# Flamingo gated block: shared weights prepared through six banks, the first up product issued after seven of nine units, tokens loaded ahead of the last raw rows

## The chip, the cores and the metric

One core of one Trainium2 chip runs one program. The metric is the device time of one execution in microseconds (us). The core's engines are TensorE (PE, with its weight loads shown as PEld), VectorE (DVE), ScalarE (ACT), GpSimd (POOL) and SyncE (SP), which here only issues transfers.

## What is computed

4096 tokens of width 256 (64 sequences of 64) pass a cross-attention block and then a feed-forward block:

```
x = x + tanh(g_xattn) * attention(layernorm(x), ctx)     # 16 heads, 4 key/value heads, RMS norm on q and k
xf = layernorm(x)
y = sum over the 2 chosen of 8 experts of p_e * (silu(xf W1_e) * (xf W2_e)) Wp_e        # hidden width 176
y = y + sigmoid(xf wg) * ((silu(xf fc1.T) * (xf fc2.T)) proj.T)                         # shared, hidden width 704
x = x + tanh(g_ffn) * y
```

Matrix products are made of three products of high and low parts (high x high, high x low, low x high), so every weight is needed as a high part and a low part, and the feed-forward weights must be transposed first.

## The kernel before, in words

The program has two blocks, one after the other. `attention_pass` walks over 32 tiles of 128 tokens. It stores the residual `x1`, the normalised tokens `x2` and their transposed high and low parts (`x2h`, `x2l`) to DRAM. `ffn_pass` (from line 911) then does four things in PE's order: it prepares the shared weights; it runs groups 0 to 3 of eight groups of 512 tokens through the shared network (line 1731); it runs 36 pairs of blocks of expert-sorted tokens (line 1796); it runs groups 4 to 7, which also add the expert results (line 1799).

**Preparation.** The list `prep` (lines 1028 and 1029) has nine units. Units 0 to 5 are the six chunks of fc1 and fc2 (128 hidden rows each, the last 64); units 6 to 8 are pairs of chunks of the output projection. For each unit PE turns four pieces into one PSUM bank (lines 1623 to 1644), ACT copies the bank into the high part (line 1286), and DVE subtracts that from the bank to give the low part (line 1419), releasing `prep_low`. Unit n uses bank n % 4, so from unit 4 on PE waits for the low part of the unit four before it. The first four fc chunks were loaded into `raw_fc` during the attention pass. Chunks 4 and 5 reuse the slots of chunks 0 and 1: `load_fc` (line 1150) waits for those to be turned. The projection's rows are one transfer (line 1173). Between its low parts DVE does the routing's picks (`picks`, line 1402), whose last step releases `hits_ready`.

**The first group.** After unit 8 PE waits for all nine low parts (line 1645) and then runs `group(0)`: for each hidden chunk c an `up` product of 12 matmuls into two PSUM results (banks 0 and 1 for even c, 2 and 3 for odd c), and two chunks later `down` (banks 4 and 5). Behind `up(0, 0)` stands `count_hits` (line 1648), which writes banks 6 and 7 for the routing. ACT takes the silu (line 1305), DVE the product `hid` (line 1557). In group 0 DVE also computes the routing (`routing`, line 1498) in steps tied to the chunks; its last step for the tokens releases `slots_ready` (line 1489).

**The sorted copy.** When `slots_ready` is there, POOL scatters every tile of `x2` twice into `sorted_x` (64 indirect transfers, line 1264) from four row buffers that SP refills (line 1170), and the expert stage begins when the last has landed (SP waits at line 1193, then loads pairs at line 1197).

**SP's order at the change** (lines 1173 to 1189): projection rows; fc chunks 4 and 5; wait for the attention's stores; tokens of group 0 (`load_tokens`, `xg_h` and `xg_l`); residual rows of group 0; wait until the six fc units are turned; experts 0 and 1 (eight transfers into `raw_fc`); four row tiles; expert projections (two transfers); tokens of group 1; residual rows of group 1.

Of the kernel before, what the change touches and what calls it, by code (L numbers as in the profile page):

```python
# [27 lines left out]
P = 128  # L28
# [18 lines left out]
SH_CHUNKS = -(-F_SHARED // P)  # L47
# [6 lines left out]
def wait_for(eng, sem, value):  # L54

    if not isinstance(value, int) or value > 0:
        eng.wait_ge(sem, value)
# [853 lines left out]
def ffn_pass(nc, ins, kept, scratch, out):  # L911
# [18 lines left out]
    with ExitStack() as es:  # L930
# [94 lines left out]
        y_in = kept["y_in"]  # L1025


        prep = [("fc", c) for c in range(SH_CHUNKS)]
        prep += [("proj", (c, c + 1)) for c in range(0, SH_CHUNKS, 2)]


        ex_prep = [(e, kind) for e in range(NE) for kind in range(KC + 1)]
# [23 lines left out]
        def prep_views(n, low):  # L1056

            kind, c = prep[n]
            bank = ps[:, n % 4, :]
            if kind == "fc":  # L1060
                dst = (w12_h, w12_l)[low]
                if c == FULL:
                    return [(bank[:, 0:KC * P].rearrange("p (k f) -> p k f", k=KC), dst[:, c, 0:KC, :])]
                return [(bank.rearrange("p (m f) -> p m f", m=2 * KC), dst[:, c, :, :])]
            dst = (wp_h, wp_l)[low]
            views = []
            for i, m in enumerate(c):
                if m < FULL:
                    views.append((bank[:, i * C:(i + 1) * C], dst[:, m, :]))
                else:  # L1070
                    tail = bank[0:HALF, i * C:(i + 1) * C]
                    views.append((tail, dst[HALF:P, m, :] if low else dst[0:HALF, m, :]))
                    if not low:
                        views.append((tail, dst[HALF:P, m, :]))
            return views
# [88 lines left out]
        @block.sync  # L1164
        def _(sp):
            def load_rows(t):

                if t >= XR:
                    sp.wait_ge(xrow_out[t % XR], t // XR * 32)
                sp.dma_start(xrow[:, t % XR, :], x2_dram[t * P:(t + 1) * P, :]).then_inc(xrow_in[t % XR], 16)  # L1170


            sp.dma_start(raw_sp, ins["shared_proj"].rearrange("(k p) f -> p k f", p=P)).then_inc(sp_in, 16)
            for c in range(RAW, SH_CHUNKS):
                load_fc(sp, c)
            attention_stored(sp)
            load_tokens(sp, 0)
            load_job(sp, 0)
            sp.wait_ge(prep_turned, SH_CHUNKS)
            fetch_expert(sp, 0)  # L1180
            fetch_expert(sp, 1)
            for t in range(XR):
                load_rows(t)
            for kc in range(KC):
                sp.dma_start(raw_ep[:, kc, :].rearrange("p (e f) -> p e f", e=NE),
                             ins["expert_proj"][:, kc * P:(kc + 1) * P, :].rearrange("e p f -> p e f")
                             ).then_inc(ep_in, 16)
            load_tokens(sp, 1)
            load_job(sp, 1)
            for t in range(XR, T):  # L1190
                load_rows(t)
            for i in range(XR):
                sp.wait_ge(xrow_out[i], len(range(i, T, XR)) * 32)

            def load_pair(row, half):

                sp.dma_start(xb[:, half, :, :], sorted_x[bass.ds(row, 2 * P), :].rearrange(
                    "(b p) c -> p b c", p=P)).then_inc(xb_in[half], 16)

            sp.wait_ge(ex_turned, len(ex_prep))  # L1200
            for half in range(2):
                load_pair(half * 2 * P, half)

            def step(k, q, m):
                if there(m, -2):
                    wait_for(sp, xb_turned, m + 1)
                    load_pair(m * 2 * P + 4 * P, q % 2)
                if isinstance(m, int) and m == 1:
                    store_job(sp, BEFORE - 1)
                if isinstance(m, int) and m == PAIRS - 2:  # L1210
                    load_tokens(sp, BEFORE + 1)
                if there(m, 3):
                    sp.wait_ge(b_taken, m - 2)
                    sp.dma_start(sorted_y[bass.ds(m * 2 * P - 6 * P, 2 * P), :].rearrange("(b p) c -> p b c", p=P),
                                 yb_sb[:, (q + 1) % 2, :, :]).then_inc(b_out[(q + 1) % 2], 16)

            for m in range(4):
                step(m // 2, m % 2, m)
            with sp.Fori(2, PAIRS // 2 - 1) as k:
                for q in range(2):  # L1220
                    step(k, q, k * 2 + q)
            for m in range(PAIRS - 2, PAIRS + 3):
                step(m // 2, m % 2, m)
            last = len(jobs) - 1
            for j in range(BEFORE + 1, BEFORE + 4):
                load_job(sp, j)
            for j in range(BEFORE, last - 1):
                n = jobs[j][0]
                if BEFORE <= n < NG - 2:
                    load_tokens(sp, n + 2)  # L1230
                store_job(sp, j)
                if j + 4 <= last:
                    load_job(sp, j + 4)
            for j, half in ((last - 1, 0), (last, 0), (last, 1), (last - 1, 1)):
                store_half(sp, j, half)
            for buf in range(4):
                sp.wait_ge(xy_out[buf], 16 * sum(2 if j >= last - 1 else 1 for j in range(len(jobs)) if jobs[j][3] == buf))
# [382 lines left out]

        @block.tensor
        def _(pe):
            for n, (kind, c) in enumerate(prep):
                if n >= 4:
                    pe.wait_ge(prep_low, n - 3)
                if n == 0:
                    pe.wait_ge(kept["raw_fc_in"], RAW * 32)
                if kind == "fc":
                    if c >= RAW:
                        pe.wait_ge(fc_in[c % RAW], c // RAW * 32)  # L1630
                    r = rows_of(c)
                    for m in range(2 * KC):
                        f, kc = m // KC, m % KC
                        at_ = m * P if c < FULL else kc * P + f * HALF
                        ins_ = pe.transpose(ps[:, n % 4, at_:at_ + r], raw_fc[0:r, c % RAW, f, kc * P:(kc + 1) * P],
                                            ident[0:r, 0:r])
                else:
                    pe.wait_ge(sp_in, 16)
                    for i, m in enumerate(c):
                        r = rows_of(m)  # L1640
                        for kc in range(KC):
                            at_ = i * C + kc * P
                            ins_ = pe.transpose(ps[0:r, n % 4, at_:at_ + P], raw_sp[:, kc, m * P:m * P + r], ident[:, :])
                ins_.then_inc(prep_turned, 1)
            pe.wait_ge(prep_low, len(prep))
            pe.wait_ge(zeroed, 4)

            def count_hits():

# [6 lines left out]
            def up(n, c, parts=(0, 1)):  # L1656

                m = n * SH_CHUNKS + c
                if c == 0 and 0 in parts:
                    pe.wait_ge(xg_in[n % 2], (n // 2 + 1) * 32)  # L1660
                wait_for(pe, h_done, m - 1)
                for f, done in enumerate((h1_done, h2_done) if c < FULL else (h2_done,)):
                    if f not in parts:
                        continue
                    for kc in range(KC):
                        ins_ = three_products(pe, ps[:, 2 * (c % 2) + f, :], w12_h[:, c, f * KC + kc, :],
                                              w12_l[:, c, f * KC + kc, :], xg_h[:, n % 2, kc, :], xg_l[:, n % 2, kc, :],
                                              kc == 0, kc == KC - 1)
                    ins_.then_inc(done, 1)
# [45 lines left out]
            def group(n):  # L1715
                for c in range(SH_CHUNKS):
                    up(n, c, (1,) if (n, c) == (BEFORE, 0) else (0, 1))
                    if (n, c) == (0, 0):
                        count_hits()
                    for m in beside.get((n, c), ()):  # L1720
                        turn_expert(m)
                    if c == 0 and n not in (0, BEFORE):
                        down(n - 1, SH_CHUNKS - 2)
                        down(n - 1, SH_CHUNKS - 1)
                    if c >= 2:
                        down(n, c - 2)
                if n == NG - 1:
                    down(n, SH_CHUNKS - 2)
                    down(n, SH_CHUNKS - 1)
# [130 lines left out]
```

## Time and profile before

| | us |
|---|---|
| median of 3 runs | 1128.15 |
| lowest, highest | 1127.71, 1128.84 |
| the profiled execution | 1127.39 |
| its span (first to last instruction) | 1125.7 |

| engine | busy us | share of the span |
|---|---|---|
| PE | 1081.6 | 96% |
| PEld | 956.2 | 85% |
| DVE | 829.9 | 74% |
| ACT | 680.3 | 60% |
| POOL | 687.4 | 61% |

The profiled execution lies 0.76 us under the median of the runs; the time that is around its span is 1.7 us. TensorE's granted clock is 1.00 (2.4 GHz) in nearly all 40 slices of the page; it falls to 0.6 and 0.8 in the two slices between 731.7 and 788 us, the change of pass. There DMA is also at its busiest of the middle of the kernel.

### The profile page before, as it was taken

Reading aid. Unit: us, or ns where it says so; the run is one execution under the profiler, and the core shown is the slowest. Engines: PE = TensorE matmul, PEld = TensorE weight load, DVE = VectorE, ACT = ScalarE, POOL = GpSimd, SP = SyncE. Lnnn points to the kernel's source line nnn. Section 1 sums busy time; section 2 is a strip of 40 time slices with the busy share of each in tenths; the row PEclk is TensorE's granted clock in tenths of the full one; section 3 lists DMA queues with packets and bytes.
Section 4 is the critical chain, followed back from the end, with each engine's and each line's share of the span. In section 5 each row is a group of like instructions: output and inputs, shape, how many; then the busy total and the mean of one; then the engine's idle time right before and its main releaser. Section 6 shows DMA issues by size and latency. Waiting matters only on the chain. (4 is left out here: it accounts for less than half of the span.)

```text
span 1125.7 us, 27463 instructions
## 1 busy us (share of the span) xinstructions
PE 1081.6 (96%) x8498; PEld 956.2 (85%) x8499; DVE 829.9 (74%) x1725; ACT 680.3 (60%) x2327; POOL 687.4 (61%) x881
## 2 busy tenths in 40 slices
PE   4899999999999999999999999878999999999997
PEld 3798888889888888888888889767887899998886
DVE  6878878887888788888878887746554666653767
ACT  4767776777677667767775776632344455554322
POOL 4777877777778777777787787731776000003775
PEclk9899999999999999999999999968999999999999
DMA  8111221121112111211211121035677344445664
GB/s 280 58 45 49 63 64 48 43 79 45 48 43 82 44 48 56 68 47 44 65 59 48 43 84 60 25 125 170 210 259 245 122 132 130 135 135 173 211 208 147
DMA packets 104113, 113.72 MB, mean 101 GB/s; under 512 B 10234, under 2 KB 90499, under 8 KB 104067
## 3 DMA queue, kind: packets, MB, share of 16 engines
q1 hardware_dynamic: 90626, 87.89, 24.6%
q0 software_dynamic: 6144, 16.79, 4.5%
q10 hardware_dynamic: 7296, 8.46, 2.4%
q8 instruction: 26, 0.43, 0.1%
q14 instruction: 21, 0.16, 0.0%
HBM read 62.76 MB, written 50.33 MB: 100 GB/s over the span
## 5 line engine op out<-in xcount | busy, mean ns | idle before, releaser
L416 ACT ACTIVATE sq_junk<-qk 128x128 bf16<-128x128 f32 x640 | 188.9, 298 | 52.8 <-DVE qk L577 52.8
L1272 POOL DMA_INDIRECT ex_all<-sorted_y,slot x64 | 67.0, 1046 | 176.7 <-DMA sorted_y<-raw_p 157.5
L361 POOL TENSOR_TENSOR rnorm<-meansq,neg_half 128x4 f32<-128x4 f32 x160 | 161.8, 1011 | 12.5
L62 PE MATMUL yb<-wo_h,ot_h 128*128 128x256 f32 x512 | 155.1, 303 | 0.0
L64 PE MATMUL yb<-wo_h,ot_l 128*128 128x256 f32 x512 | 144.6, 282 | 0.0
L63 PE MATMUL yb<-wo_l,ot_h 128*128 128x256 f32 x512 | 144.3, 282 | 0.0
L366 POOL TENSOR_TENSOR qk<-qk,rnorm 128x512 f32<-128x512 f32 x128 | 135.6, 1060 | 10.1
L562 DVE TENSOR_TENSOR qt_l<-turn,qt_h 128x512 f16<-128x512 f32 x128 | 85.6, 689 | 63.4 <-ACT qt_h L519 63.1
L416 ACT ACTIVATION_READ_ACCUMULATOR sq_junk<-qk 128x1 f32 x640 | 121.1, 189 | 0.0
L577 DVE TENSOR_TENSOR qk<-work,bias 128x512 f32<-128x512 f32 x160 | 106.0, 679 | 15.6 <-PE work L64 15.6
L343 POOL TENSOR_TENSOR probs<-probs,row_max 128x512 f32<-128x512 f32 x64 | 67.0, 1047 | 82.6 <-DVE row_max L601 82.6
L62 PE MATMUL work<-wq_h,xc_h 128*128 128x512 f32 x256 | 104.2, 407 | 3.6 <-DVE wq_l L538 3.6
L431 ACT ACTIVATE probs<-probs 128x512 f32<-128x512 f32 x64 | 40.0, 626 | 109.6 <-POOL probs L343 109.6
L350 POOL TENSOR_TENSOR probs<-probs,row_inv 128x512 f32<-128x512 f32 x64 | 69.0, 1078 | 55.4 <-DVE row_inv L586 55.3
L63 PE MATMUL work<-wq_l,xc_h 128*128 128x512 f32 x256 | 101.1, 395 | 0.0
L64 PE MATMUL work<-wq_h,xc_l 128*128 128x512 f32 x256 | 101.0, 395 | 0.0
L780 PE MATMUL turn<-ident,qk 128*128 128x128 f32 x640 | 96.8, 282 | 3.3 <-DVE xc_l L557 2.0
L62 PEld LDWEIGHTS yb<-wo_h,ot_h 128*128 128x128 f32 x512 | 97.5, 190 | 0.8 <-issue 0.5
L63 PEld LDWEIGHTS yb<-wo_l,ot_h 128*128 128x128 f32 x512 | 97.7, 191 | 0.0
L64 PEld LDWEIGHTS yb<-wo_h,ot_l 128*128 128x128 f32 x512 | 97.1, 190 | 0.0
L1305 ACT ACTIVATE act_s<-ps 128x512 f32<-128x512 f32 (+1 forms) x48 | 28.7, 598 | 109.6 <-PE ps L64 109.5
L519 ACT ACTIVATE qt_h<-turn 128x512 f16<-128x512 f32 x128 | 73.1, 595 | 36.0 <-PE turn L780 35.9
(221 smaller groups left out, 3450.0 us busy)
## 6 DMA issues: line engine op xcount, KB each, us to landing
sorted_x<-zeros SPq DMA_DIRECT2D x32, 288.0 KB, 2.7
raw_p<-sorted_x SPq DMA_DIRECT2D x36, 256.0 KB, 2.7
sorted_y<-raw_p SPq DMA_DIRECT2D x36, 256.0 KB, 2.2
xt<-in_x_dram SPq DMA_DIRECT2D x32, 128.0 KB, 2.1
ct<-in_ctx_dram SPq DMA_DIRECT2D x32, 128.0 KB, 2.2
xr<-in_x_dram SPq DMA_DIRECT2D x32, 128.0 KB, 2.0
x_scratch<-x SPq DMA_DIRECT2D x32, 128.0 KB, 1.7
x_scratch<-xn SPq DMA_DIRECT2D x32, 128.0 KB, 1.8
```

Source lines behind the costliest of these rows:

```text
L62: eng.matmul(out, stat_hi, mov_hi, start=first, stop=False)
L63: eng.matmul(out, stat_hi, mov_lo, start=False, stop=False)
L64: return eng.matmul(out, stat_lo, mov_hi, start=False, stop=last)
L343: pool.tensor_tensor(probs[:, heads, :], probs[:, heads, :], row_max[:, heads].unsqueeze(2).broadcast_to([P, Q8, SEQ]), ALU.subtract).then ...
L350: pool.tensor_tensor(probs[:, heads, :], probs[:, heads, :], row_inv[:, heads].unsqueeze(2).broadcast_to([P, Q8, SEQ]), ALU.mult).then_inc ...
L361: pool.tensor_tensor(rnorm[:, s], meansq[:, s], neg_half[:, s], ALU.pow).then_inc(rn_ready, 1)
L366: pool.tensor_tensor(part, part, rnorm[:, s].unsqueeze(2).broadcast_to([P, 4, HD]), ALU.mult).then_inc(normed, 1)
L416: ins_ = act.activation(sq_junk[:, col:col + HD], qk[:, col:col + HD], ACT.Square, scale=1.0 / QK_GAIN, accum_out=sumsq[:, 4 * j + h:4 * j ...
L519: act.activation(qt_h[:, :, 4 * j:4 * j + 4, :], turn[:, 1 - j % 2, :].rearrange("p (h b n) -> p b h n", h=4, b=2), ACT.Copy).then_inc(qk_ ...
L562: dve.tensor_tensor(qt_l[:, :, 4 * j:4 * j + 4, :], turn[:, 1 - j % 2, :].rearrange("p (h b n) -> p b h n", h=4, b=2), qt_h[:, :, 4 * j:4 ...
L577: dve.tensor_tensor(dst, work[:, bank_of[j], :], bias[:, col:col + BANK], ALU.add).then_inc(proj_taken, 1)
L780: ins_ = pe.transpose(turn[:, bank, i * P:i * P + P], qk[:, col + i * HD:col + (i + 1) * HD], ident[:, :])
```

## The change

`BANKS = 6` and banks 2 to 7 take the place of four banks 0 to 3. The units are reordered: fc chunks 0 to 3, then the three projection units, then fc chunks 4 and 5. PE turns seven units, issues `up(0, 0)` (banks 0 and 1) with a wait for the first low part alone, then turns the last two units, then waits for six low parts and issues `count_hits`; `up(0, 1)` waits for all nine. SP waits for the attention's stores and loads the tokens of group 0 before fc chunks 4 and 5, and it waits for nine turned units, not six, before experts 0 and 1.

```diff
-        prep = [("fc", c) for c in range(SH_CHUNKS)]
+        prep = [("fc", c) for c in range(RAW)]
         prep += [("proj", (c, c + 1)) for c in range(0, SH_CHUNKS, 2)]
+        prep += [("fc", c) for c in range(RAW, SH_CHUNKS)]
+        BANKS = 6
+        prep_bank = lambda n: 2 + n % BANKS
...
-            bank = ps[:, n % 4, :]
+            bank = ps[:, prep_bank(n), :]
...
             sp.dma_start(raw_sp, ins["shared_proj"].rearrange("(k p) f -> p k f", p=P)).then_inc(sp_in, 16)
+            attention_stored(sp)
+            load_tokens(sp, 0)
             for c in range(RAW, SH_CHUNKS):
                 load_fc(sp, c)
-            attention_stored(sp)
-            load_tokens(sp, 0)
             load_job(sp, 0)
-            sp.wait_ge(prep_turned, SH_CHUNKS)
+            sp.wait_ge(prep_turned, len(prep))
...
-            for n, (kind, c) in enumerate(prep):
-                if n >= 4:
-                    pe.wait_ge(prep_low, n - 3)
+            def turn_shared(n):
+
+                kind, c = prep[n]
+                if n >= BANKS:
+                    pe.wait_ge(prep_low, n - BANKS + 1)
...
                 ins_.then_inc(prep_turned, 1)
-            pe.wait_ge(prep_low, len(prep))
-            pe.wait_ge(zeroed, 4)
+
+            FIRST_UP = RAW + SH_CHUNKS // 2
+            for n in range(FIRST_UP):
+                turn_shared(n)
...
                     pe.wait_ge(xg_in[n % 2], (n // 2 + 1) * 32)
+                if n == 0:
+                    pe.wait_ge(prep_low, 1 if c == 0 else len(prep))
...
                     if (n, c) == (0, 0):
+                        for i in range(FIRST_UP, len(prep)):
+                            turn_shared(i)
+                        pe.wait_ge(prep_low, BANKS)
+                        pe.wait_ge(zeroed, 3)
                         count_hits()
```

## Rows read from the trace of the kernel before

**Rows 1.** Windows: us, busy time of PE, PEld, DVE, ACT, POOL, clock, DMA
```profile
760.00:790.00 30.00, 27.05 (x130) 22.38 (x129) 21.12 (x51) 9.83 (x18) 4.39 (x4) 0.83 0.53 166
790.00:878.00 88.00, 87.17 (x494) 71.03 (x492) 43.73 (x87) 36.25 (x77) 58.91 (x60) 1.00 0.71 231
```

**Rows 2.** Timeline of PE: start, us, line, out<-in, count, idle before and releaser
```profile
750.98 3.65 PE L1635 MATMUL ps<-ident,raw_fc 128*128 128x128 f32 x16 [1.72 <-PEq L78]
756.22 1.71 PE L1635 MATMUL ps<-ident,raw_fc 128*128 128x128 f32 x8 [1.60 <-DVE w_l L1419]
757.86 1.12 PE L1643 MATMUL ps<-ident,raw_p 128*128 128x128 f32 x4
...
764.46 0.79 PE L62 MATMUL ps<-xg_h,w_h 128*128 128x512 f32 x1 [2.54 <-DVE wp_l L1419]
...
769.74 0.68 PE L1653 MATMUL ps<-work,ones 128*128 128x256 f32 x2
...
770.51 0.58 PE L62 MATMUL ps<-xg_h,w_h 128*128 128x512 f32 x1
```

**Rows 3.** Timeline of SP's queue: start, us to issue, line, transfer
```profile
752.09 2.02 SPq L1154 DMA_DIRECT2D raw_fc<-in_L_ffn_shared_fc_dram  x4
754.29 0.44 SPq L1118 DMA_DIRECT2D xg_h<-x2h_scratch  x1
754.78 0.47 SPq L1118 DMA_DIRECT2D xg_l<-x2l_scratch  x1
...
757.96 0.34 SPq L1159 DMA_DIRECT2D raw_fc<-in_L_ffn_expert_fc_dram  x1
...
766.85 0.60 SPq L1118 DMA_DIRECT2D xg_l<-x2l_scratch  x1
```

**Rows 4.** DMA issues of these rows, projection rows first: size, us to landing
```profile
raw_p<-n_L_ffn_shared_proj_dram SPq DMA_DIRECT2D x1, 704.0 KB, 4.4
raw_fc<-in_L_ffn_shared_fc_dram SPq DMA_DIRECT2D x2, 128.0 KB, 3.4
xg_l<-x2l_scratch SPq DMA_DIRECT2D x1, 512.0 KB, 5.9
xg_l<-x2l_scratch SPq DMA_DIRECT2D x1, 512.0 KB, 7.1
```

**Rows 5.** Timeline of ACT around the last units and the first silu
```profile
757.35 1.00 ACT L1286 ACTIVATE w_h<-ps 128x512 fp32r<-128x512 f32 x2 [1.99 <-PE ps L1635]
...
763.00 1.28 ACT L1305 ACT_TABLE_LOAD   x1
767.42 0.60 ACT L1305 ACTIVATE act_s<-ps 128x512 f32<-128x512 f32 x1 [3.13 <-PE ps L64]
```

**Rows 6.** Timeline of DVE: a last low part, the first two hid products, slots
```profile
761.90 0.41 DVE L1419 TENSOR_TENSOR w_l<-ps,w_h 128x256 fp32r<-128x256 f32 x1
...
769.98 0.69 DVE L1557 TENSOR_TENSOR hid<-ps,act_s 128x512 f32<-128x512 f32 x1 [5.58 <-PE ps L64]
...
773.72 0.69 DVE L1557 TENSOR_TENSOR hid<-ps,act_s 128x512 f32<-128x512 f32 x1 [1.48 <-PE ps L64]
...
784.01 0.19 DVE L1489 CAST slot<-slot_f 128x64 uint32<-128x64 f32 x1
```

**Rows 7.** Windows where the granted clock changes (columns as in Rows 1)
```profile
739.00:740.00 1.00, 1.00 (x10) 1.00 (x9) 0.65 (x2) 0.00 (x0) 0.00 (x0) 0.90 0.02 8
749.50:750.00 0.50, 0.00 (x0) 0.00 (x0) 0.00 (x0) 0.00 (x0) 0.00 (x0) 0.50 0.80 264
769.50:770.00 0.50, 0.50 (x3) 0.40 (x2) 0.02 (x1) 0.00 (x0) 0.00 (x0) 0.58 1.19 321
```

**Rows 8.** Timeline: the last scatter on POOL, the first expert work of PE
```profile
872.06 0.96 POOL L1264 DMA_INDIRECT sorted_x<-xrow,slot  x1 [0.30 <-issue]
878.66 0.66 PE L1753 MATMUL ps<-ident,raw_p 128*128 128x128 f32 x4 [1.39 <-DMA raw_p<-sorted_x]
```

**Rows 9.** Timeline of PE: the first up product of group 1
```profile
788.79 0.40 PE L62 MATMUL ps<-xg_h,w_h 128*128 128x512 f32 x1
```

More of the change, by code:

```diff
@@ L1634, in _ @@
                         at_ = m * P if c < FULL else kc * P + f * HALF
-                        ins_ = pe.transpose(ps[:, n % 4, at_:at_ + r], raw_fc[0:r, c % RAW, f, kc * P:(kc + 1) * P],
+                        ins_ = pe.transpose(ps[:, prep_bank(n), at_:at_ + r], raw_fc[0:r, c % RAW, f, kc * P:(kc + 1) * P],
                                             ident[0:r, 0:r])
@@ L1642, in _ @@
                             at_ = i * C + kc * P
-                            ins_ = pe.transpose(ps[0:r, n % 4, at_:at_ + P], raw_sp[:, kc, m * P:m * P + r], ident[:, :])
+                            ins_ = pe.transpose(ps[0:r, prep_bank(n), at_:at_ + P], raw_sp[:, kc, m * P:m * P + r],
+                                                ident[:, :])
                 ins_.then_inc(prep_turned, 1)
-            pe.wait_ge(prep_low, len(prep))
-            pe.wait_ge(zeroed, 4)
+            FIRST_UP = RAW + SH_CHUNKS // 2
+            for n in range(FIRST_UP):
+                turn_shared(n)
             def count_hits():
```

## The prediction

> **What bounds the kernel now.** I read the table of engines first: PE is busy 96% of the span, so a change pays only where PE idles or runs slowly. The 40 slices put that place between 732 and 788 us, where the clock digits are 6 and 8. The windows confirm it: from 790 to 878 PE is busy 87.17 of 88 us at full clock, but from 760 to 790 only 27.05 of 30, at a mean clock of 0.83 [rows 1]. The timeline of PE shows what happens there [rows 2]. Sixteen turns end at 754.63. PE then waits until 756.22; the row names a DVE low part, but the raw rows of chunk 4 are the later releaser: issued from 752.09 and 3.4 us under way [rows 3, 4]. Nine turned units end at 761.92, and PE waits 2.54 us for the last low part before the first up product at 764.46. That product takes 5.28 us (764.46 to 769.74), since the clock is at 0.50 (1.2 GHz); the next product starts at 770.51, at 1.00. The clock fell by 749.5, after a nearly idle stretch from 744 on, and rose at about 769.9, so 5.4 us after the dense run began [rows 7]. One earlier rise, at 739.1, came some 6 us after dense work began near 733.
>
> Two later places decide whether a gain here arrives. The routing on DVE runs through group 0 and ends at 784.2 with the slots [rows 6]; POOL scatters from then until 873.0, and PE's first expert work waits 1.39 us for the rows sorted so [rows 8]. So the expert stage is at present started by the scatter, not by PE: the gain at the end of the kernel is what the slots gain, plus nothing for PE.
>
> **The change, step by step**, on the time axis of the profiled execution.
>
> Tokens. The attention's last store was issued at 750.0 and landed after 2.0 us, so SP's wait ends at about 752.1, when it issued the first raw rows before [rows 3]. The tokens then go out at 752.1 and 752.6 instead of 754.29 and 754.78, 2.2 us earlier. Landing took 5.9 us for the second one; the second such load of the kernel, in a deeper queue, took 7.1 [rows 4]. The bounds are so 758.5 and 759.7. I take 758.5, since the same projection rows are ahead of it and 0.4 MB of raw rows now stand behind it.
>
> Turns. Units 0 to 3 are as before. Unit 4 is now a projection unit and waits for its rows: issued at 750.93, 4.4 us, so 755.3 [rows 4]. With six banks no unit up to 5 waits for a low part, and unit 6 waits for the first only, there since 754.7. A unit takes 3.65 / 4 = 0.91 us at half clock [rows 2], so three end at 758.1. The first up product starts at the later of 758.1 and 758.5: **758.5** instead of 764.46.
>
> The product takes 5.28 us at half clock and ends at 763.8. The chunks 4 and 5 (issued near 753.1 to 754.9, at 3.4 us or the 5.9 of the tokens ahead of them) are there by 761, before PE asks: they cost no wait. Their eight turns took 1.71 us at half clock [rows 2]. From there on the clock matters. If it rises 5.4 us after 758.5, at 763.9, the turns take half, and end at 764.8; if it stays low, at 765.5. Behind the last turn come ACT's copy (about 0.4 of the 1.00 for a full and a half unit, rows 5), DVE's low part (0.41, rows 6) and some 0.1 between them, 0.95 in all. DVE's own queue is no hindrance: the nine low parts and the picks that kept it busy until 764.4 shrink by the two fc chunks that it now does last, so it is free at 763.4. The hit counts (0.77 at half clock, 769.74 to 770.51) fit beside this. So `up(0, 1)` starts at 765.8 (low clock: 766.4), against 770.51: PE gains **4.7** (4.1).
>
> Slots. ACT now has its table load of 1.28 us [rows 5] behind the last copy, so not before 765.3 + 1.28 = 766.6, where before it was hidden under the wait for the product. The silu (0.60) ends at 767.2, the `hid` product runs to 767.9, the counts and two of the additions (1.34) to 769.3; the second `hid` product starts then. Its PE work is ready at 765.8 + 3.2 = 769.0, by the 3.2 that lie between 770.51 and 773.72. Before, this second product started at 773.72, and from there to 784.2 DVE had no idle time, so this is the step that sets the slots: they gain 773.72 - 769.3 = **4.4** (3.7 at low clock). PE, waiting for the first `hid` at its third product (768.6) and for the first low part at 771.3, has 0.7 us or more to spare at both.
>
> SP's queue. Experts 0 and 1 (8 transfers), four row tiles, expert projections, tokens and residuals of group 1 now wait for nine turned units: 764.8 to 765.5 instead of 757.96. Group 1's second token transfer was issued 8.9 us after that release and took 7.1 [rows 3, 4], so it lands at 780.8 to 781.5. It is used at 788.79 before [rows 9], 784.1 now: 2.6 us of cover, no cost. The first row tiles are there by 773, the scatter asks at 780. Scatter and the transfers that ACT issues by group keep their places to each other within 0.3 us, so I cost the scatter's length at zero.
>
> Sum: 1127.39 - 4.4 = 1122.99 on the profiled execution, which lies 0.76 under the median of the runs; from that median, 1128.15 - 4.4 = **1123.8**.
>
> The table load is the place where a row leaves something open. The row shows 1.28 us and then 3.13 of idle time that ends with PE, so what ACT needs before the next activation is not seen: between 0 and 3.13 us more. I take 0, the row's own duration.
>
> The Trainium skill (ScalarE: Activation LUTs, "What ACT_TABLE_LOAD costs") gives about 1283 ns for the load, which agrees with this row, and a drain of about 1380 ns on top; an estimate from that page would put the slots at 3.1 instead of 4.4 us gained and the time at 1125.1.
>
> **The rivals.**
>
> The silu comes late (0.15). Something behind the table load, where before it was idle anyway, holds ACT. At the middle of the range, 1.5 us, the first `hid` product ends at 769.4, PE waits 0.8 us at its third product, and the slots gain 2.9: 1125.2. Against: no row shows a stop. For: no row excludes it. The page's drain named above is a case of it.
>
> The clock rises earlier (0.15). The turns from 755.3 on and the product behind them leave a gap of only 0.4 us, where before the same units were 0.3 to 2.5 us apart. If the rise follows the turns by 5.4 us, at 760.7, the rest of the product runs at full clock, `up(0, 1)` starts when DVE's low parts are through, at 764.5, and the gain is 5.9: 1122.3. Against: turns that filled 2/3 of 756 to 762 did not lift the clock.
>
> The tokens are later than the turns, or the clock is (0.14). With 7.1 us of landing the product starts at 759.7 and all behind it slips by 1.2: 1125.0. With a clock that stays low into `up(0, 1)` (half a product more, 1.4 us, on top of the 3.7): gain 2.3, 1125.9. In the limit the change does not do what it says: tokens landing after 764.5 leave nothing of it, 1128.2 (0.04); the 2.2 us by which they are issued earlier speak against it.
>
> Slower: the tokens of group 1 (0.03). Its queue on SP is held 7 us longer and then sends 17 transfers at once. It decides from a landing at 784.1; PE then waits for `up(1, 0)`, and everything behind it, the scatter's fetches too. To end 0.2% slower the landing must be at 790.9, 17 us after issue: 1130.5. The 7.1 of the row, in such a burst too, speaks against it; a burst that meets the scatter's first fetches speaks for it.
>
> **How the numbers follow.** The forecast has 0.49; the rivals 0.15, 0.15, 0.14, 0.04, 0.03. A difference under 0.2% (2.3 us) can't be told from no change here. The forecast, the early clock, the late silu and most of the late tokens are faster by more: 0.86. Within: 0.10. Slower: 0.04, the tokens of group 1 and what else a longer scatter could cost. The range takes in 1122.3 with half a microsecond of scatter in the executions and 1125.9: 1121.8 to 1126.1.
>
> **What would show it.** In the changed kernel's profile: the first product starts near 758.5 and names no DVE low part; three projection units stand behind the first sixteen turns from 755.3; eight turns of fc rows stand behind the product without a wait; the table load stands near 765.3 with the silu right behind it; `slot` is ready at 779.8; the first expert work is at 874.3 and still waits for the scattered rows. The prediction is wrong if the product starts after 760, if the clock is still at 0.50 at 766, if a gap longer than 0.1 us follows the table load, or if the 4.4 us of the slots are not found at the expert stage.

## The result, and the profile after

The changed kernel takes 1124.18 us (median of 7 runs, 1122.74 to 1125.09) against 1128.15 before (7 runs): a ratio of 0.9965, 95% interval 0.9954 to 0.9976. Repeated later on another occasion, beside other kernels, it gave 0.9975 (0.9964 to 0.9986). So it is 2.8 to 4.0 us faster, where 4.4 were forecast. The profiled execution took 1123.72 us, its span is 1122.0.

The timeline of PE, which answers to [rows 2]:

```profile
751.29 3.65 PE L1640 MATMUL ps<-ident,raw_fc 128*128 128x128 f32 x16 [1.32 <-PEq L78]
755.80 2.82 PE L1648 MATMUL ps<-ident,raw_p 128*128 128x128 f32 x12 [0.86 <-DMA raw_p<-n_L_ffn_shared_proj_dram]
759.74 0.79 PE L62 MATMUL ps<-xg_h,w_h 128*128 128x512 f32 x1 [1.12 <-DMA xg_l<-x2l_scratch]
...
764.26 0.99 PE L1640 MATMUL ps<-ident,raw_fc 128*128 128x128 f32 x8
765.18 0.70 PE L1661 MATMUL ps<-work,ones 128*128 128x256 f32 x2
765.71 0.59 PE L1662 MATMUL ps<-work,below 128*128 128x256 f32 x2
766.60 0.50 PE L62 MATMUL ps<-xg_h,w_h 128*128 128x512 f32 x1 [0.29 <-DVE w_l L1422]
...
784.78 0.40 PE L62 MATMUL ps<-xg_h,w_h 128*128 128x512 f32 x1
```

Read it from the brackets, PE's idle time and what ended it; a turn is a transpose of a piece of the weights, and the first row is the first of them. The waits for low parts ahead of the first product are gone, and two waits for transfers are in their place, 0.86 us for the projection rows and 1.12 for the low parts of the tokens. The first turn of this execution is 0.31 us later than that of before, since the attention pass took that much longer; so differences between executions are taken below from the first turn. The second product starts 15.31 us after it (766.60 - 751.29), where it was 19.53 before: 4.2 us gained.

SP's queue, with the landing of the token transfers from the list of DMA issues (compare [rows 3, 4]):

```profile
752.41 0.38 SPq L1121 DMA_DIRECT2D xg_h<-x2h_scratch  x1
752.84 0.47 SPq L1121 DMA_DIRECT2D xg_l<-x2l_scratch  x1
753.35 2.62 SPq L1157 DMA_DIRECT2D raw_fc<-in_L_ffn_shared_fc_dram  x4
...
765.28 0.33 SPq L1162 DMA_DIRECT2D raw_fc<-in_L_ffn_expert_fc_dram  x1
...
773.02 1.11 SPq L1121 DMA_DIRECT2D xg_l<-x2l_scratch  x1
```
```profile
xg_h<-x2h_scratch SPq DMA_DIRECT2D x1, 512.0 KB, 4.9
xg_l<-x2l_scratch SPq DMA_DIRECT2D x1, 512.0 KB, 6.9
...
xg_l<-x2l_scratch SPq DMA_DIRECT2D x1, 512.0 KB, 7.6
```

The low parts took 6.9 us to land and not 5.9. The tokens of group 1 (7.6, the last row) are there at 780.6 and used at 784.78, so 4.2 us of cover are left.

ACT and DVE, which answer to [rows 5, 6]:

```profile
764.89 0.87 ACT L1289 ACTIVATE w_h<-ps 128x512 fp32r<-128x512 f32 x2 [5.20 <-PE ps L1640]
765.78 1.28 ACT L1308 ACT_TABLE_LOAD   x1
767.08 0.60 ACT L1308 ACTIVATE act_s<-ps 128x512 f32<-128x512 f32 x1
```
```profile
765.52 1.02 DVE L1422 TENSOR_TENSOR w_l<-ps,w_h 128x512 fp32r<-128x512 f32 x2 [1.73 <-ACT w_h L1289]
767.78 0.69 DVE L1560 TENSOR_TENSOR hid<-ps,act_s 128x512 f32<-128x512 f32 x1 [1.24 <-ACT act_s L1308]
...
769.75 0.69 DVE L1560 TENSOR_TENSOR hid<-ps,act_s 128x512 f32<-128x512 f32 x1
...
780.05 0.20 DVE L1492 CAST slot<-slot_f 128x64 uint32<-128x64 f32 x1
```

The silu starts 0.02 us after the table load ends (765.78 + 1.28 = 767.06). The write of the slots starts at 780.05, 3.96 us earlier than before.

The clock, the last turn of expert weights and the start of the expert stage (windows, timeline of PE, SP's waits between 760 and 880 us; the waits' columns are total, count, longest):

```profile
763.00:763.50 0.50, 0.50 (x3) 0.40 (x2) 0.49 (x3) 0.00 (x0) 0.00 (x0) 0.68 0.00 0
```
```profile
871.31 0.66 PE L1721 MATMUL ps<-ident,raw_p 128*128 128x128 f32 x4
...
874.77 0.66 PE L1767 MATMUL ps<-ident,raw_p 128*128 128x128 f32 x4 [1.43 <-DMA raw_p<-sorted_x]
```
```profile
SPq L1196 <- DMA sorted_x<-xrow,slot: 7.9, 1, 7.9
...
SPq L1203 <- PE ps L1721: 3.7, 1, 3.7
```

The same in the kernel before, PE's last turn of expert weights and SP's wait for it:

```profile
875.24 0.65 PE L1711 MATMUL ps<-ident,raw_p 128*128 128x128 f32 x4
```
```profile
SPq L1200 <- PE ps L1711: 1.4, 1, 1.4
```

The clock rose near 763.3 (a mean of 0.68 in this window), 3.6 us after the product began, against 5.4 before. And the rows of SP speak against the prediction: after the last scattered rows have landed (L1196), SP waits 3.7 us more for PE's last turn of expert weights (L1203), and only then loads the first pair. PE's wait of 1.43 us is the landing of that load. In the kernel before the same wait is 1.4 us. In these two executions PE, not the scatter, starts the expert stage. From the second product to that last turn PE takes the same time in both, 104.71 us (871.31 - 766.60) and 104.73 (875.24 - 770.51), so what it gains ahead of the second product is still there at the expert stage.

### The profile page after: what moved, and what is told of

Its sections match the earlier page's. It is cut to its first block, busy times and chain, and to the rows that moved or that the text cites. A ratio compares the mean times of both kernels' runs of the same rounds, so it can differ in the third digit from the quotient of the medians.

```text
span 1122.0 us, 27466 instructions
## 1 busy us (share of the span) xinstructions
PE 1080.9 (96%) x8498; PEld 956.0 (85%) x8499; DVE 829.6 (74%) x1725; ACT 679.3 (61%) x2327; POOL 687.2 (61%) x881
## 4 chain that ended last, share of the span: by engine, by line
PE 92%; DVE 4%; DMA 2%; ACT 1%; issue 1%; SPq 0%; POOL 0%; POOLq 0%; DVEq 0%
PE work L62 9%; PE work L64 9%; PE work L63 9%; PE turn L780 7%; PE ps L62 6%; PE ps L63 6%; PE ps L64 6%; PE yb L62 6%; PE yb L64 5%; PE yb L63 5%; PE work L807 5%; PE turn L822 2%; PE ps L1693 2%; PE ps L1695 2%; PE ps L1698 2%; PE turn L751 2%
```

## The experiments

The theory after the result: what counts is when PE starts the second product; the gain comes from the product that PE runs while it used to wait; the tokens start that product; and the expert stage begins at the later of two ends, PE's last turn and the scatter. The main rival is the prediction's, that the scatter alone sets the expert stage. Ratios are to the kernel before, in the same rounds.

**1. Old order of transfers.** In the changed kernel, chunks 4 and 5 are loaded ahead of the tokens again.

```diff
-            attention_stored(sp)
-            load_tokens(sp, 0)
             for c in range(RAW, SH_CHUNKS):
                 load_fc(sp, c)
+            attention_stored(sp)
+            load_tokens(sp, 0)
```

> The changed kernel with SP's old order: raw rows of chunks 4 and 5 ahead of the tokens of group 0. If the early issue of the tokens starts the first product, both token transfers are issued some 2 us later, they land 1.3 us later (near 761.0 where the changed kernel had 759.7), the first product starts there, and the time is 1125.5, 1.3 us above the changed kernel. If the order of issue makes no difference because all these transfers share the same engines, the landing is within 0.3 us and the time is that of the changed kernel, 1124.2.

1126.28 us, ratio 0.9974 (0.9963 to 0.9985). The profile shows the step as expected:

```profile
761.80 0.79 PE L62 MATMUL ps<-xg_h,w_h 128*128 128x512 f32 x1 [2.78 <-DMA xg_l<-x2l_scratch]
```

The first turn is at 751.63 here, so the product starts 10.2 us after it, against 8.4 and 8.9 in two executions of the changed kernel: 1.2 to 1.7 us later. The tokens were issued 2.2 us later. In time, 0.9974 lies between the two ratios of the changed kernel (0.9965 and 0.9975), so what arrives at the end is under what the runs can tell. The order matters to the wait; its worth in the total stays open, and the intervals allow anything from nothing to over 2 us.

**2. The product behind all nine units.** Banks and both orders stay.

```diff
-            FIRST_UP = RAW + SH_CHUNKS // 2
+            FIRST_UP = len(prep)
...
-                    pe.wait_ge(prep_low, 1 if c == 0 else len(prep))
+                    pe.wait_ge(prep_low, len(prep))
```

> The changed kernel with all nine units turned and all nine low parts waited for ahead of the first product; six banks, unit order and token order stay. If the gain is the product that PE runs while it would wait, all of it goes: the product starts near 765, 1128.2 to 1128.6, the time of the kernel before or a little over it. If the six banks and the orders bring a part of their own, the product starts at 763 or earlier and the time is 1126.5 or less.

1128.51 us, ratio 1.000 (0.9989 to 1.0010): the whole gain is gone. The product starts behind the last low part again, 13.7 us after the first turn (13.5 before):

```profile
761.86 1.38 PE L1640 MATMUL ps<-ident,raw_fc 128*128 128x128 f32 x8 [4.40 <-DMA raw_fc<-in_L_ffn_shared_fc_dram]
765.45 0.77 PE L62 MATMUL ps<-xg_h,w_h 128*128 128x512 f32 x1 [2.21 <-DVE w_l L1422]
```

The first row shows what the product covers in the changed kernel: the rows of chunks 4 and 5 are late (4.40 us of idle time), as they now queue behind the tokens. So the edit takes away the product and lays this wait open at once; whether the six banks and the new unit order would bring something without the early product, under the old order of transfers, was not run.

**3. Four banks in place of six.** `BANKS = 4`, with the wait ahead of the counts left out, as those banks are no longer shared.

> The changed kernel with four preparation banks (2 to 5) in place of six. If the tokens start the first product, the waits of units 4 to 6 for low parts (0.3 to 0.6 us in all) end before the tokens land: no change, 1124.2 within 0.5. If the banks are needed, the seventh unit is turned a microsecond later and so is everything behind it: 1125.2.

1126.20 us, ratio 0.9980 (0.9969 to 0.9992). By the ratio that is 0.6 us over the repeated changed kernel (0.9975), inside both intervals. The profiled execution is the slowest of the twelve, 1130.59 us; its first turn alone is 2.7 us later than in the changed kernel's profile. In it the seventh unit does wait (0.85 us for a low part), and PE then waits 1.39 us for the tokens all the same:

```profile
760.80 1.12 PE L1648 MATMUL ps<-ident,raw_p 128*128 128x128 f32 x4 [0.85 <-DVE w_l L1422]
763.31 0.80 PE L62 MATMUL ps<-xg_h,w_h 128*128 128x512 f32 x1 [1.39 <-DMA xg_l<-x2l_scratch]
```

The six banks are not what brings the gain; a few tenths can't be excluded.

**4. The token order alone, in the kernel before.** The same edit as in 1, turned round and made in the kernel before.

> The kernel before with the tokens loaded ahead of the raw rows of chunks 4 and 5, nothing else changed. The tokens were no bound there, and the raw rows were: they land 3 us later, unit 4 is turned near 759.5 in place of 756.2, five units then follow at 0.9 us each, and the first product starts 1.5 us later: 1129.6. If the low parts on DVE alone set the first product, the time stays at 1128.2.

1130.10 us, ratio 1.0012 (1.0001 to 1.0023), so 1.4 us slower. Unit 4 waits 5.52 us for the raw rows:

```profile
759.93 1.70 PE L1635 MATMUL ps<-ident,raw_fc 128*128 128x128 f32 x8 [5.52 <-DMA raw_fc<-in_L_ffn_shared_fc_dram]
```

The early tokens do harm unless the unit order keeps PE away from those rows. The other way round nothing is shown: the new unit order with the old order of transfers is experiment 1, and it kept the gain as far as the runs can tell.

**5 and 6. The scatter delayed.** Four memsets on POOL between the slots and the first scatter in experiment 5, fourteen in 6, in the changed kernel.

```diff
             pool.wait_ge(slots_ready, 1)
+            for i in range(4):
+                pool.wait_ge(consts_made, 8 + i)
+                pool.memset(spare[:, :], 0.0).then_inc(consts_made, 1)
```

> The changed kernel with four memsets of 512 columns on POOL between the slots and the first scatter, about 2.5 us. In the changed kernel's profile SP waits 3.7 us for PE's last expert turn after the last scattered rows have landed. If PE's last turn starts the expert stage, this cover takes all of it and the time is that of the changed kernel within 0.5. If the end of the scatter starts it, as the prediction had it, all 2.5 us arrive.

> The same with fourteen memsets, about 8 us. If PE's last turn starts the expert stage, the 3.7 us of cover are used up first and some 4 to 5 us arrive. If the end of the scatter starts it, all 8 arrive.

Four memsets moved the first scatter by 2.2 us; the median is 1126.07, ratio 0.9977 (0.9963 to 0.9992), against 1125.62 and 0.9975 for the changed kernel beside it: 0.2 us arrive by the ratio, 0.45 by the medians. But the runs spread from 1122.59 to 1132.85, and with these intervals 2.2 us can't be excluded. Fourteen memsets moved it by 8.1 us; the time is 1134.47, ratio 1.0048 (1.0035 to 1.0062), 8.9 us over the changed kernel by the medians and 8.2 by the ratios. That is what the rival forecast for experiment 6, where the theory expected 4 to 5 us; so neither fits both. The profile of experiment 6 shows where the cover went:

```profile
780.35 8.18 POOL L1266 MEMSET spare<- 128x512 f32 x14 [20.86 <-DVE slot L1496]
788.72 1.24 POOL L1271 DMA_INDIRECT sorted_x<-xrow,slot  x1 [0.19 <-issue]
...
878.84 0.96 POOL L1271 DMA_INDIRECT sorted_x<-xrow,slot  x1 [0.30 <-issue]
```
```profile
884.31 1.12 PE L1771 MATMUL ps<-ident,raw_p 128*128 128x128 f32 x4 [11.23 <-DMA raw_p<-sorted_x]
```

From first to last start its scatter took 90.1 us, and 91.0 in the profile of experiment 5 (its slowest execution), where the changed kernel's took 85.3 and 87.5 in two profiles and that of before 87.5. A slack of 3.7 us less 4.8 of a longer scatter leaves nothing. The length of the scatter so moves by 5 us between profiles, more than the slack, which fits the wide spread once the scatter is pushed. Why the pushed scatters are the longest, and whether their fetches meet other transfers of the groups differently, was not tried. These two experiments don't decide between theory and rival; 7 and 8 do.

**7 and 8. A shorter scatter, in both kernels.** The last four of 32 tiles are left out of the scatter, which ends it some 10 us earlier. Their rows never reach `sorted_x`, so neither of these kernels computes the right output; PE's work stays the same.

```diff
-            for t in range(T):
+            for t in range(T - XR):
                 pool.wait_ge(xrow_in[t % XR], (t // XR + 1) * 16)
```

> The changed kernel with the last four of 32 tiles left out of the scatter (their rows never reach sorted_x), so that the scatter ends some 10 us before PE's last expert turn in every execution. If the expert stage starts at the later of the two and the scatter is last in some executions only, the median falls by 0.5 to 1.5 us and the spread of the runs narrows to 1 us. If the scatter is never last, nothing changes. If it always is last, the time falls by 2 us or more.

> The kernel before with the same four tiles left out of the scatter. With the scatter out of the race, the difference to the run above is what PE gains ahead of its second product alone: 4.0 us. If the gain had come through the slots and the scatter, the difference between these two would be far under 4.

Changed kernel: 1124.92, ratio 0.9967 (0.9954 to 0.9979). Kernel before: 1128.35, ratio 1.0001 (0.9993 to 1.0010). The difference of the ratios, 0.0034, is 3.8 us, as large as with the whole scatter (4.0 and 2.8). So the gain does not need the slots and the scatter. SP's wait for PE's last turn is 9.8 us in both profiles. The kernel before is the plainest case: its scatter ends some 10 us earlier and its time stays within 1.1 us either way. The median did not fall and the spread did not narrow, against my expectation: in the median execution of either kernel the scatter is not last by more than the intervals, about 1 us, can hide.

**9. Five row buffers** for the scatter in place of four, in the changed kernel.

> The changed kernel with five row buffers for the scatter in place of four. POOL's waits for rows were 4 to 8 us in all of a scatter; a fifth buffer gives each refill 2.5 us more, which takes most of them. If the scatter is last in some executions, the median falls by 0.5 to 1 us; if never, nothing.

1124.95, ratio 0.9972 (0.9962 to 0.9983): no change, although the scatter takes 83.4 us in its profile and SP's wait for PE is 8.4 us. It says the same as 7.

**10. The wait for the tokens split.** The first product runs the eight matmuls on the high parts, then waits for the low parts.

```diff
+                if (n, c) == (0, 0):
+                    for f in range(2):
+                        for kc in range(KC):
+                            for w in (w12_h, w12_l):
+                                pe.matmul(ps[:, f, :], w[:, 0, f * KC + kc, :], xg_h[:, 0, kc, :],
+                                          start=kc == 0 and w is w12_h, stop=False)
+                    pe.wait_ge(xl_first, 16)
...
```

> The changed kernel with a semaphore of its own for the low parts of group 0's tokens: the first product runs its eight matmuls on the high parts first, waits for the low parts, then runs the other four. The high parts landed at 757.3, so the product starts when the turns end, near 758.6 in place of 759.7, and the low parts are there before it asks. If the tokens are the last wait ahead of the product, the time is 1.0 us under the changed kernel. If the chunk rows or the low parts of the last two units catch up with it, 0.3 us or nothing.

1123.27 (5 runs, 1122.71 to 1123.59), ratio 0.9951 (0.9938 to 0.9964), 2.4 us under the changed kernel beside it, more than the 1.0 expected; the interval covers 1.0 too. The product starts at 759.24, right behind the turns and 7.0 us after the first turn at 752.25. The second product starts at 13.6 us, 1.7 to 2.0 earlier than in the changed kernel; some of that is the clock, which rose 2.0 us after this product began. It is the test that shows the tokens' wait to be on the path. It does not separate PE from the scatter: the write of the slots starts 27.1 us after the first turn, where it was 28.8 and 29.1 in the changed kernel, so the slots gained as much as PE. And in this profile the scatter is the later of the two: PE's last turn ends at 870.92, and SP loads the first pair 0.6 us after it, with no wait for PE.

```profile
870.27 0.65 PE L1735 MATMUL ps<-ident,raw_p 128*128 128x128 f32 x4
```
```profile
871.55 6.13 SPq L1201 DMA_DIRECT2D raw_p<-sorted_x  x4
```

The same holds, by 0.6 to 1.5 us, in the profiles of experiments 2, 3 and 4. The two ends lie so close that either can be the last.

**11. A version that beats both.** The split, five row buffers, and `up(0, 1)` behind eight low parts, with the ninth awaited at `up(0, 2)`.

> The wait for the low parts of the tokens split off, the second product behind eight low parts in place of nine, and five row buffers. 1.7 us from the split as measured in its profile, 0.4 from the eighth low part, and up to 1 from the scatter: 1.5 to 2.5 us under the changed kernel, 0.994 of the kernel before or less. If the scatter starts the expert stage, only the split's part arrives: 0.995.

1121.85 (5 runs, 1120.75 to 1123.71), ratio 0.9946 (0.9933 to 0.9959): 6.1 us under the kernel before and 3.1 under experiment 9 in the same rounds. The second product starts 13.3 us after the first turn. Against experiment 10 (0.9951) the ratio is lower by 0.0005, inside both intervals, so what the two additions bring on top of the split is not shown.

```profile
757.74 0.79 PE L1676 MATMUL ps<-xg_h,w_h 128*128 128x512 f32 x1
...
764.14 0.50 PE L62 MATMUL ps<-xg_h,w_h 128*128 128x512 f32 x1 [0.35 <-DVE w_l L1423]
```

**12. The changed kernel again.**

> The changed kernel itself beside these runs, unchanged: 0.35% under the kernel before. Its profile shows how far the wait for the tokens, the rise of the clock and the length of the scatter move from one execution to the next: tokens within 1 us, clock within 2 us of the first look.

1125.62, ratio 0.9975 (0.9964 to 0.9986). The low parts of the tokens took 7.4 us to land, 0.5 more than in the first profile, PE waited 1.60 us, and SP's wait for PE's last turn was 1.5 us in place of 3.7.

## Why the prediction was right or wrong

The time (1123.8 against 1124.18) and the sign were right, and the repeated run (1125.62) is in the range too, with a gain of 2.8 to 3.1 us in place of 4.4. Its steps were not all right, and the closeness of the number is in part luck.

- **Where PE lost time, and that the product fills it:** right. Experiment 2 takes the product back and loses all of the gain.
- **The start of the first product:** the term was too small. 758.5 was taken from the shorter landing of 5.9 us; 6.9 and 7.4 were measured, nearer to the other bound of 7.1. From the first turn, the product starts 8.4 us later and not 7.5; in experiment 12 it starts at 760.29, past the 760 that was named as a sign of being wrong. The reason given, that the raw rows now stand behind the tokens, did not keep the landing short: the low parts took 5.1 to 6.3 us in the three profiles that load the rows first (before, experiments 1 and 8) and 6.4 to 8.1 in the ten that load the tokens first and list it. So part of the 2.2 us of earlier issue is lost again; why was not tried.
- **The turns:** right. The projection rows landed at 755.8 (755.3 forecast) and three units took 2.8 us as forecast.
- **The product and the clock:** 5.28 us forecast, 4.52 measured, as the clock rose after 3.6 us and not 5.4. This error gave back 0.8 of the 0.9 us lost on the tokens, which is luck: in experiments 1 and 5, with the same first product, it took 5.28 and 5.29 us.
- **The tail behind the last turn:** 0.95 us forecast, 1.35 measured (765.25 to 766.60). I had counted the last unit's copy and low part alone; the full unit ahead of it is still in the queues of ACT and DVE, whose two low parts take 1.02 us. So the second product starts at 766.3 on the axis of before, not at 765.8, and PE gains 4.2 us, not 4.7. (The 0.77 us of the hit counts were called half clock, but the clock had risen at 769.9; no term hung on it.)
- **The slots:** right. They were forecast to be ready at 779.8 and are at 780.25 (780.05 + 0.20), on an axis shifted by 0.31. The table load did come out of its cover and cost DVE time, and PE had the slack for it: its timeline shows no wait at the third product.
- **The silu comes late:** this rival is refuted. The rows show 0.02 us between table load and silu. The Trainium skill (ScalarE: Activation LUTs, "What ACT_TABLE_LOAD costs") has 1283 ns for the load, and the row agrees; it adds a drain of about 1380 ns for every switch, and here the measurement differs: from the end of ACT's last copy (764.89 + 0.87) to the silu at 767.08 there are 1.32 us in all, the load and 0.04. The estimate from that page should have read 3.0 us for the slots, 4.4 less 1.38, and not 3.1; its time of 1125.1 fits 3.0.
- **The scatter starts the expert stage: wrong.** This is the step that failed. I read PE's wait of 1.39 us for the sorted rows [rows 8] as the end of the scatter and did not look at SP's own waits, where the row for PE's last turn stands with 1.4 us. Experiments 7 and 8 give 3.8 us with the scatter out of the race. The gain is PE's: 4.2 us from the first turn to the second product, and as much at PE's last turn of expert weights. The number came out well because slots and PE gained nearly the same (4.4 and 4.7 in the forecast, 4.3 and 4.2 from the first turn in the profiles), which is luck and not the mechanism. Under the wrong mechanism any gain of PE beyond the slots would be called worthless; no run here has such a gain with the whole scatter, as in experiment 10 too the slots moved with PE.
- **The scatter's length:** costed at zero, with 0.3 us of play. From first to last start it was 85.3 us in the first profile of the changed kernel and 87.5 in the second, against 87.5 before, so it moves by far more than that from one execution to the next.
- **The tokens of group 1:** right, with 4.2 us of cover where 2.6 were forecast.

## What to carry to other kernels

A preparation phase in which the main engine waits for others is a place for the first piece of main work whose own operands are ready; once that piece is there, its operand transfers become the wait, and a wait that covers two transfers is worth splitting in the order in which they are used. A reorder of transfers is to be checked against the order of the work that uses them: alone, it made this kernel slower. Before a stage's start is put down to the engine named in its wait, read the waits of the queue that issued the transfer too: the last of them is the true start. When two chains end closer together than one execution differs from the next, a profile only says which was last that time; shortening one of them and comparing medians says which counts.

## What the runs showed of the hardware

The rise of the clock from 0.50 to 1.00 moves between executions of the same work. With one and the same code ahead of it and in it, the first product took 4.52 and 4.36 us in the two profiles of the changed kernel, 5.29 and 4.35 in those of experiments 5 and 6, and 2.87 in those of experiments 7 and 9. In experiment 7 the rise came during the turns, 3.7 us after the first, and held through 2.89 us without matmuls (windows):

```profile
754.00:755.00 1.00, 0.70 (x4) 0.30 (x2) 0.92 (x2) 1.00 (x3) 1.00 (x1) 0.64 0.97 362
755.00:756.00 1.00, 0.67 (x6) 0.67 (x7) 0.93 (x3) 0.44 (x1) 0.94 (x2) 1.00 1.02 332
```
```profile
759.75 0.50 PE L62 MATMUL ps<-xg_h,w_h 128*128 128x512 f32 x1 [2.89 <-DMA xg_l<-x2l_scratch]
```

So the clock can rise while PE runs nothing but turns. It need not stay: in the profile of experiment 6 it rose during the turns too (a mean of 0.82 between 756 and 757 us, then 1.00), but it was back at 0.50 when the product began at 759.95, after 2.66 us without matmuls. The early clock, a rival with a chance of 0.15, was real in experiment 7's profile: the second product then starts 13.9 us after the first turn instead of 15.3. That is 1.4 us in one execution, about as much as the parts of this change taken singly, and a single profile can't tell the two apart.
